# Row loads in three parts, square roots as powers on GpSimd, and a second row block split there, in a fused graph attention kernel

## The diff under test

The rows x are loaded in three parts, and the sums, means and differences of each bank of tiles are taken as it arrives; TensorE turns and multiplies the banks in an interleaved order. The bias and weight products of VectorE move behind the row norms. The adjacency's first part is loaded ahead of the attention weights. The memsets of q_ops move from GpSimd to VectorE, and the constant rows of k_ops from GpSimd to ScalarE. For the own rows, two ScalarE square roots become GpSimd powers (0.5 and -0.5), and the table loads around them are dropped. Of the second block of rows, ScalarE writes the float32 projection to memory on the chip, and GpSimd rounds it and subtracts, instead of ScalarE and VectorE out of the matmul's banks. Six adjacency exponential halves are now issued ahead of the high parts of the projections and four among them, where it was four and eight. Left out of the diff are new tensors, new semaphores and moved helper functions.

```diff
@@ -86,8 +86,8 @@
 LEAD = 4
 WARM_COLS = 4 * [BANK] + 5 * [2 * D] + 3 * [D] + 3 * [2 * D]
 EXTRA_SUMS = ((0, 2), (2, 6), (6, TILES))
-EXPS_AFTER = ((6,), (2, 5, 6))
-MAXIMA_AFTER = ((4, 4), (1, 3, 4))
+EXPS_AFTER = ((6,), (5,))
+MAXIMA_AFTER = 5
 EARLY_MAXIMA = 3
 EARLY_HALVES = 3
...
         @block.sync
         def _(sp):

-            sp.dma_start(x_rows[:], x.rearrange("(p t) d -> p t d", t=TILES)).then_inc(x_loaded, 16)
+            for b, t0, n in ROW_BANKS:
+                sp.dma_start(x_rows[:, t0:t0 + n, :], x.rearrange("(p t) d -> p t d", t=TILES)[:, t0:t0 + n, :]).then_inc(x_loaded[b], 16)
             sp.dma_start(w0_sb[:, 0:D], w0_t).then_inc(w0_loaded, 16)
             sp.dma_start(bias_b[:], bias.to_broadcast([P, D])).then_inc(bias_loaded, 16)
             sp.dma_start(adj_mine_sb, adj_mine.rearrange("(p t) r -> p t r", t=TILES)).then_inc(adj_mine_loaded, 16)
             sp.dma_start(mine_x[0:HALF, :, :], x_mine.rearrange("(s p) d -> p s d", s=2)).then_inc(mine_loaded, 16)
             sp.dma_start(carry_sb[:], carry.to_broadcast([P, 2 * Z])).then_inc(mine_loaded, 16)
-            sp.dma_start(wqk_sb, wqk.rearrange("p (w h j) -> p w h j", w=2, h=H)).then_inc(w_loaded, 16)
-            sp.dma_start(wv_sb, wv).then_inc(w_loaded, 16)
             for i, (t0, t1) in enumerate(((0, 4), (4, 8), (8, TILES))):
                 sp.dma_start(adj[:, t0:t1, :], adj_t.rearrange("(p t) n -> p t n", t=TILES)[:, t0:t1, :]).then_inc(adj_loaded[i], 16)
+                if i == 0:
+                    sp.dma_start(wqk_sb, wqk.rearrange("p (w h j) -> p w h j", w=2, h=H)).then_inc(w_loaded, 16)
+                    sp.dma_start(wv_sb, wv).then_inc(w_loaded, 16)
             sp.dma_start(wo_sb[:], wo.rearrange("p (h d) -> p h d", h=H)).then_inc(wo_loaded, 16)
             sp.dma_start(earlier_sb[:], earlier).then_inc(wo_loaded, 16)

...
                 k, p0, n = STORES[i]
                 r0 = BLOCKS[k][0] + p0
                 for w, (arr, width) in enumerate(((q_split, D), (k_split, D), (pair_split, D // 2))):
-                    sp.wait_ge(low_done, 5 * k + min(2 * w + 2, 5))
+                    sp.wait_ge((low_done, late_low_done)[k], min(2 * w + 2, 5))
                     sp.dma_start(arr[:, r0 * width:(r0 + n) * width].rearrange("r (p j) -> p r j", j=width),
...
-            pads = [buf[:, N:PADN] for buf in k_ops] + [buf[:].bitcast(F32) for buf in q_ops + pair_ops] + [buf[:] for buf in v_sb + part_max]
+            pads = [buf[:, N:PADN] for buf in k_ops] + [buf[:].bitcast(F32) for buf in pair_ops] + [buf[:] for buf in v_sb + part_max]
             for part in pads:
                 nc.gpsimd.memset(part, 0.0).then_inc(pads_set, 1)
-            nc.gpsimd.memset(o_t[:], 0.0).then_inc(o_pads_set, 1)
-            pool.wait_ge(xt_ready, len(ROW_BANKS))
+            nc.gpsimd.memset(root_power[:], 0.5).then_inc(powers_set, 1)
+            nc.gpsimd.memset(inverse_root_power[:], -0.5).then_inc(powers_set, 1)
+            pool.wait_ge(xt_ready, 1)
...
+            nc.gpsimd.memset(o_t[:], 0.0).then_inc(o_pads_set, 1)
+            pool.wait_ge(o_pads_set, 2)
...
             pool.wait_ge(w_loaded, 32)
             nc.gpsimd.tensor_tensor(wpair_sb[:], wqk_sb[:, 1, :, 1::2], wqk_sb[:, 1, :, 0::2], ALU.subtract).then_inc(wpair_ready, 1)
             pool.wait_ge(wpair_ready, 1)
-            for i, g in enumerate(GROUPS):
-                pool.wait_ge(pads_set, len(pads) + 3 * i)
-                for buf in k_ops:
-                    nc.gpsimd.memset(buf[g + SPLIT_ROWS:g + 2 * SPLIT_ROWS, 0:N].bitcast(F32), TWO_ONES).then_inc(pads_set, 1)
-            pool.wait_ge(pads_set, PADS)
-
-
             ts(ident_half[:], ident[:], 1.0, 1.0, ALU.mult, ALU.mult).then_inc(ident_half_set, 1)
...
-            for t in range(EARLY_SHIFTS, TILES):
+            def split_late_rows(c):
+
+                n, part = BLOCKS[1][1], stage[1][c // 2]
+                pool.wait_ge(high_done, 7 + c + 1)
+                whole = late_rows[c][0:n, :].rearrange("p (h j) -> p h j", j=D if c < 4 else D // 2)
+                ts(part[0:n, high_rows(c), :], whole, 1.0, 1.0, ALU.mult, ALU.mult).then_inc(late_high_done, 1)
+                pool.wait_ge(late_high_done, c + 1)
+                tt(part[0:n, low_rows(c), :], whole, part[0:n, high_rows(c), :], ALU.subtract).then_inc(late_low_done, 1)
+
+            for t in range(EARLY_SHIFTS, EARLY_MAXIMA):
                 shift_adj(t)
-                if t == EARLY_MAXIMA:
-                    pool.wait_ge(blocks_ready, Z)
-                if t >= EARLY_MAXIMA:
-                    split_adj(t - EARLY_MAXIMA)
-            for t in range(TILES - EARLY_MAXIMA, TILES):
+            pool.wait_ge(powers_set, 2)
+            M = slice(0, HALF)
+            pool.wait_ge(own_squared, 2)
+            pool.wait_ge(own_sums, 1)
+            squares = own_stat[M, at_own["un2"]:at_own["un2"] + 2, :]
+            ts(squares, squares, MIN_NORM * MIN_NORM, 1.0, ALU.max, ALU.mult).then_inc(squares_kept, 1)
+            pool.wait_ge(squares_kept, 1)
+            tt(own_stat[M, at_own["un"]:at_own["un"] + 2, :], squares, root_power[M], ALU.pow).then_inc(own_roots, 1)
+            pool.wait_ge(own_sums, 2)
+            tt(own_stat[M, at_own["r"], :], own_stat[M, at_own["un2"], :], inverse_root_power[M], ALU.pow).then_inc(own_roots, 1)
+            pool.wait_ge(own_roots, 2)
+            shift_adj(EARLY_MAXIMA)
+            pool.wait_ge(blocks_ready, Z)
+            for t in range(2):
+                split_adj(t)
+            shift_adj(EARLY_MAXIMA + 1)
+            for c in range(5):
+                shift_adj(EARLY_MAXIMA + 2 + c)
+                split_late_rows(c)
+            for t in range(EARLY_MAXIMA + 7, TILES):
+                shift_adj(t)
+            for t in range(2, TILES):
                 split_adj(t)
             pool.wait_ge(adj_split, TILES)
...
+
+            act.wait_ge(two_ones_set, 1)
+            for g in GROUPS:
+                for buf in k_ops:
+                    rows = slice(g + SPLIT_ROWS, g + 2 * SPLIT_ROWS)
+                    nc.scalar.activation(buf[rows, 0:N].bitcast(F32), two_ones[rows, :].to_broadcast([SPLIT_ROWS, N // 2]), ACT.Copy).then_inc(pads_set, 1)
...
                 square_bank(*bank)
-                if bank[0] == 1:
-                    load_table(ACT.Sqrt)
+            load_table(ACT.Sqrt)
...
             load_table(ACT.Exp)
             next_exp(EARLY_HALVES)
-            load_table(ACT.Sqrt)

             for s in range(2):
                 act.wait_ge(sup_ready, s + 1)
                 nc.scalar.activation(mine_sq[M, s, :], mine_sup[M, s, :], ACT.Square,
                                      accum_out=own_stat[M, at_own["un2"], s:s + 1]).then_inc(own_squared, 1)
-            act.wait_ge(own_squared, 2)
-            answer(own_stat[M, at_own["un"]:at_own["un"] + 2, :], own_stat[M, at_own["un2"]:at_own["un2"] + 2, :], ACT.Sqrt)
+            next_exp(1)
             answer(own("th"), own("rn"), ACT.Tanh)
-            answer(own("un"), own("un2"), ACT.Sqrt)
-            load_table(ACT.Exp)
+            next_exp(2)
             act.wait_ge(mine_turned, 1)
             act.wait_ge(mine_loaded, 32)
...
                 act.wait_ge(proj_done, 7 * k + c + 1)
                 src = bank_of(k, c)[0:n, :]
                 if c < 5:
-                    w = c // 2
-                    dst = stage[k][w][0:n, high_rows(c), :]
+                    dst = late_rows[c][0:n, :].rearrange("p (h j) -> p h j", j=D if c < 4 else D // 2) if k else stage[k][c // 2][0:n, high_rows(c), :]
                     src = src.rearrange("p (h j) -> p h j", j=D if c < 4 else D // 2)
...
             act.wait_ge(ones_set, 2)
-            next_exp(1)
             for k in range(2):
                 for c in range(7):
                     high_part(k, c)
...
+                    if (h, i) == (1, 0):
+                        act.wait_ge(late_low_done, 5)
...
             link(nc.vector.memset(o_ps[:], 0.0))
+            for buf in q_ops:
+                nc.vector.memset(buf[:].bitcast(F32), 0.0).then_inc(pads_set, 1)
             dve.wait_ge(stat_set, 1)
...
-            dve.wait_ge(x_loaded, 16)
-            for t in range(TILES):
-                ins = nc.vector.bn_stats(row_stats[A, t, :], x_rows[A, t, :])
-            link(ins)
-            link(tt(st("mean2"), row_stats[A, :, 1], row_stats[A, :, 4], ALU.add))
             for b, t0, n in ROW_BANKS:
-                stt(out=centred[A, t0:t0 + n, :], in0=st("mean2")[:, t0:t0 + n].unsqueeze(2).to_broadcast([ROWS, n, D]), scalar=-0.5,
-                    in1=x_rows[A, t0:t0 + n, :], op0=ALU.mult, op1=ALU.add).then_inc(rows_ready, 1)
+                dve.wait_ge(x_loaded[b], 16)
+                for t in range(t0, t0 + n):
+                    ins = nc.vector.bn_stats(row_stats[A, t, :], x_rows[A, t, :])
+                link(ins)
+                part = slice(t0, t0 + n)
```

(114 more changed lines are left out.)

## The computation

```python
h = jnp.maximum(_layernorm(x, axis=-1), 0.0)
x = x + _L0_gnn_ref(h, adj, L0_gnn_weight, L0_gnn_bias)
h = jnp.maximum(_layernorm(x, axis=-1), 0.0)
x = x + _L1_gnn_ref(h, adj, adj, L1_gnn_Wq, L1_gnn_Wk, L1_gnn_Wv, L1_gnn_Wo)

# _L0_gnn_ref (hyperbolic graph convolution, curvature 1)
mv = mobius_matvec(weight, x, C_IN)
res = proj(mv, C_IN)
hyp_bias = proj(expmap0(bias[None, :], C_IN), C_IN)
h = proj(mobius_add(res, hyp_bias, C_IN), C_IN)
xt = logmap0(h, C_IN)
support_t = adj @ xt
h = proj(expmap0(support_t, C_IN), C_IN)
xt = jax.nn.relu(logmap0(h, C_IN))
h = proj(expmap0(xt, C_OUT), C_OUT)

# _L1_gnn_ref (n = 1354 rows, d = 128 slices, h = 8)
q = (x @ Wq.T).reshape(d, n, h)
k = (x @ Wk.T).reshape(d, n, h)
v = (x @ Wv.T).reshape(d, n, h)
a = jnp.einsum('dnh,dmh->dnm', q, k) * scale
a = a + spatial_encoding + edge_encoding      # both are adj
a = jax.nn.softmax(a, axis=2)
out = jnp.einsum('dnm,dmh->dnh', a, v)
return out.reshape(n, h * d) @ Wo.T
```

## Baseline

| what | before |
|---|---|
| time, median of 3 runs | 404.09 us (404.05 to 404.74) |
| time of the profiled execution | 404.13 us |
| its span in the profile (slowest core) | 402.3 us |
| TensorE busy | 391.2 us (97%) |
| VectorE busy | 377.3 us (94%) |
| ScalarE busy | 363.5 us (90%) |
| GpSimd busy | 339.6 us (84%) |
| busy from 0 to 28 us: TensorE, VectorE, ScalarE, GpSimd | 24.4, 19.1, 13.8, 7.5 us |
| busy from 50 to 65 us: TensorE, VectorE, ScalarE, GpSimd | 13.3, 15.0, 14.4, 10.2 us |
| busy from 100 to 370 us: TensorE, VectorE, ScalarE, GpSimd | 269.9, 268.2, 266.8, 264.6 us |

### Profiler output for the unedited kernel

The page is one execution under the profiler, slowest core; times in us unless marked ns, Lnnn a source line. Parts: engine busy times, 40 slices in busy tenths (PEclk is TensorE's granted clock), DMA queues, the critical chain, the costliest instruction groups (busy, mean ns, idle before and its releaser), DMA issues. The chain is left out here.

```text
span 402.3 us, 9452 instructions; the slowest of 8 cores (401.2 to 402.3 us)
## 1 busy us (share of the span) xinstructions
PE 391.2 (97%) x3211; PEld 161.5 (40%) x3211; DVE 377.3 (94%) x933; ACT 363.5 (90%) x630; POOL 339.6 (84%) x284
## 2 busy tenths in 40 slices
PE   6999998999999999999999999999999999999997
PEld 2756943443333333333333333333333333333344
DVE  3888899899999999999999999999999999999783
ACT  1768899699999999999999999999999999998881
POOL 7005267399999999999999999999999999999991
PEclk9899999999999999999999999999999999999999
DMA  5999335611111101010201010101010101010100
GB/s 170 269 332 328 107 94 117 128 43 22 32 24 26 30 22 31 20 32 21 40 11 40 12 38 12 41 11 40 13 40 10 40 12 39 16 43 15 30 2 10
DMA packets 25181, 23.76 MB, mean 59 GB/s; under 512 B 18703, under 2 KB 21817, under 8 KB 24622
## 3 DMA queue, kind: packets, MB, share of 16 engines
q1 hardware_dynamic: 25134, 23.16, 22.4%
HBM read 19.55 MB, written 3.51 MB: 57 GB/s over the span
## 5 line engine op out<-in xcount | busy, mean ns | idle before, releaser
L614 POOL TENSOR_TENSOR ring<-ring,adj_sb 124x722 f32<-124x722 f32 x176 | 302.6, 1735 | 7.2 <-ACT ring L805 2.0
L805 ACT ACTIVATE ring<-t_ps 124x842 f32<-124x842 f32 (+1 forms) x176 | 146.5, 832 | 0.0
L1343 PE MATMUL o_ps<-ring,v_sb 124*9 124x339 f32 (+4 forms) x1408 | 133.1, 450 | 1.1 <-DVE o_sb L1072 0.7
L1035 DVE TENSOR_REDUCE part_max<-s_ps 128x1 f32<-128x510 f32 (+1 forms) x171 | 114.2, 668 | 0.9 <-PE s_ps L1287 0.6
L1044 DVE CUSTOM_DVE_ANT_0 diff<-s_ps,diff 128x422 f32<-128x422 f32 (+1 forms) x171 | 101.3, 592 | 1.1 <-ACT diff L749 0.6
L1315 PE MATMUL t_ps<-q_ops,k_ops 64*128 64x512 f16 (+1 forms) x440 | 101.0, 381 | 0.4 <-ACT ring L805 0.2
L749 ACT ACTIVATE diff<-s_ps 128x422 f32<-128x422 f32 (+1 forms) x171 | 90.3, 528 | 5.7 <-PE s_ps L1278 2.8
L1287 PE MATMUL s_ps<-k_ops,q_ops 63*128 63x510 f16 (+1 forms) x171 | 71.9, 421 | 0.0
L1278 PE MATMUL s_ps<-pair_ops,q_ops 63*128 63x422 f16 (+1 forms) x171 | 66.7, 390 | 0.2 <-ACT diff L749 0.2
L1296 PE MATMUL s_ps<-k_ops,q_ops 63*128 63x422 f16 (+1 forms) x171 | 62.2, 364 | 0.7 <-DVE part_max L1044 0.6
L1065 DVE TENSOR_TENSOR ring<-t_ps,adj_sb 124x512 f32<-124x512 f32 x88 | 60.2, 684 | 1.9 <-ACT t_ps L810 1.7
(11 more groups left out here) (212 smaller groups left out, 375.6 us busy)
## 6 DMA issues: line engine op xcount, KB each, us to landing
adj_sb<-in_adj_t SPq DMA_DIRECT2D x2, 2708.0 KB, 24.5
k_ops<-k_split SPq DMA_DIRECT2D x68, 42.3 KB, 2.0
q_ops<-q_split SPq DMA_DIRECT2D x32, 84.6 KB, 2.4
adj_sb<-in_adj_t SPq DMA_DIRECT2D x1, 2031.0 KB, 33.6
ring<-in_wqk SPq DMA_DIRECT2D x1, 1024.0 KB, 11.8
ring<-in_adj_mine SPq DMA_DIRECT2D x1, 1001.0 KB, 11.5
v_sb<-v_rows SPq DMA_DIRECT2D x17, 47.6 KB
o_cols<-o_sb SPq DMA_DIRECT2D x45, 11.9 KB
```

The costliest lines, as they stand in the source:

```text
L614: tt(probs[t][A, cols], probs[t][A, cols], adj[A, t, cols], ALU.mult).then_inc(pool_probs, 1)
L805: nc.scalar.activation(probs[i][A, first:EDGES[2]], pair_ps[A, first:EDGES[2]], ACT.Exp, scale=SCALE).then_inc(exp_done, 1)
L1035: nc.vector.reduce_max(part_max[h % 2][:, s, 1:2], max_ps(m)[0][2], AX_X).then_inc(singles_maxed, 1)
L1343: ins = mm(o_ps[32 * c:32 * c + VROW, at:at + w], v_sb[b][0:ROWS, t * VROW:(t + 1) * VROW], probs[t][0:ROWS, c0:c0 + w], start=t == 0, sto ...
```

## Forecast, written ahead of the run

The matmul loop runs with every engine nearly full, so the change can only move when it begins. Gains of 2.7 + 0 + 0.7 = 3.4 us took 404.1 to 400.7 us, between 398.4 and 403.0 us.

## On the chip

The kernel needs nearly the same time, 0.36% less.

| what | before | after |
|---|---|---|
| time, median of 5 runs | 404.09 us (404.05 to 404.74) | 402.79 us (401.81 to 402.96) |
| ratio, 95% interval | 1 | 0.9964 (0.9952 to 0.9975) |
| time of the profiled execution | 404.13 us | 402.79 us |
| its span (slowest core) | 402.3 us | 401.0 us |
| median span of the cores of each die | 401.6 and 401.9 us | 398.7 and 398.8 us |

What follows compares the result with a forecast made beforehand.

Steps and rivals of the forecast that it cites:

- The opening: Row statistics ahead of the loop: with three row loads VectorE starts earlier and the norms come near 12 us; 2.7 us gained.
- The own rows: Roots as GpSimd powers: four ScalarE table loads saved, mostly hidden, two hand-overs cost about that; 0, within 0.7 us.
- The second block: Second row block: VectorE loses five subtractions, 3.2 us; GpSimd gets them and becomes last to arrive; 0.7 us kept.
- The sum: Whole kernel: 2.7 + 0 + 0.7 = 3.4 us gained, from 404.1 to 400.7 us.
- The rival named for a slower time: Before the loop: GpSimd's power and 512-wide operations take twice the assumed time, near 405.5 us; slower by over 0.2%: 0.07.

## Looking back

### Why the prediction was half right

The main cause of the measured outcome: the change lengthened TensorE's idle wait ahead of the own rows' transposes from 0.87 to 1.77 us on the slowest core. The granted clock then fell to 1.2 GHz on two of eight cores while they ran the first projections (4.35 us instead of 2.82 us on the slowest), and the slowest core kept 1.3 us of a gain of 3 us that the median core of each die shows (401.6 and 401.9 us became 398.7 and 398.8 us). That core had also opened 1.1 us behind core 1, as it had before the change. The kernel of before with nothing but this wait lengthened to 1.77 us took 405.61 us instead of 404.09 us, and five of its cores lost their clock there. With the wait of the changed kernel filled by unread products no core did, and the kernel took 401.73 us instead of 402.79 us, with executions that overlap. A second loss lies on every core: with the two roots back on ScalarE instead of GpSimd the kernel took 400.39 us, and about 1.0 us of that is a shorter path.

- **The opening, predicted 2.7 us for row sums that start when the first third of the rows is there: right in kind, a little small.** The first rows were used at 4.1 us, just ahead of the 4.2 to 5 us that were estimated, and the root behind the norms came 2.3 us earlier. On the slowest core TensorE also worked slower in this stretch (four transposes of the first bank 1.03 us, 0.59 us on core 1), which put ScalarE's table load behind the norms.
- **The own rows, predicted 0 within 0.7 us because two hand-overs to GpSimd were to cost about what they save: the step that failed.** The stage by itself stayed within the bound (0.33 us longer), by luck, as it was made up of two larger terms. The powers took 1.03 and 0.70 us, and with the two roots back on ScalarE the stage was 1.0 us shorter. Against this, the memsets of k_ops no longer run on GpSimd beside it, and VectorE's small operations there took 0.17 us instead of 0.45 and 0.62 us. And what the stage leads to was put at nothing: the longer chain to the normed rows, and two short unread products fewer behind the own rows' adjacency products, widened TensorE's wait. The prediction priced the chain and not what an idle TensorE does to the clock of the products behind it, which was 1.6 us on a core that had opened in time (400.3 against 398.7 us).
- **The second block, predicted 0.7 us kept of the 3.2 us that VectorE no longer spends on subtractions: right in kind and about right in size.** GpSimd did become the last to arrive, 2.1 us behind the key weights, with late splits of 2.0 us each. From the first projection to the end the cores that kept their clock there gained 0.8 us over the kernel before. The move by itself is worth more: with the split alone put back on VectorE, cores that kept their clock took 399.9 to 400.4 us instead of 398.7 us. The end follows TensorE's first extra sum more closely than GpSimd (321.6 to 322.3 us lie between them on the cores before and after the change, with the change 0.3 us more than before), and with the change that sum comes ahead of GpSimd's first product of the loop.
- **The sum, 3.4 us.** It was formed from one core's rows. For a core that keeps its clock it nearly holds: 2.9 and 3.1 us came off the median cores of the two dies. As the time is that of the slowest of eight cores, a loss that hits two of them counts in full. That the 402.79 us still lay between 398.4 and 403.0 us is owed to the width of the range, and not to the mechanism, in which the clock had no place.
- **The rival named for a slower time** (powers and wide operations on GpSimd twice as dear, some 405.5 us) met a true weakness in the powers, which cost about 1.0 us against the roots, and no more. The wide operations took what was assumed: 2.0 us a late split, for an estimate of 2.1 us.

TensorE: Matmul & The Clock Gate of the Trainium skill says, in its section on HAM oscillation, that a TensorE that waits between short batches of products is set back to the lower clock. The traces agree in direction: 0.24 us of idle time ahead of the transposes, no core; 1.77 us, five of eight. Here it was a single wait and not a series. The same page of the Trainium skill says, in its section on what is actually happening, that the window in which TensorE's activity is watched runs freely and does not start anew with the kernel. That two, or five, and not all of eight cores fell after the same wait is in keeping with it, but no run here shows where in such a window a core was.

SBUF — State Buffer of the Trainium skill says, in the section on who interferes with whom, that a VectorE operation in a two-port mode and a GpSimd operation block each other for an entire instruction, and that tensor_scalar is among the operations that can enter such a mode. The rows agree with it as far as they go: the 0.45 and 0.62 us operations were of this kind, beside GpSimd's memsets, and neighbouring reciprocals took 0.16 us. No run here moved those memsets alone.

### What to carry to other kernels

Where a change makes an engine's chain ahead of TensorE longer or thins out the products that keep it occupied, work out TensorE's new idle time and look at what runs behind it, on every core: a wait that costs nothing by itself can halve the rate of the next matmuls on some cores, and a kernel is as slow as its slowest core. Compare the median core with the slowest one before looking for a cause in the changed lines. A transcendental of a few numbers is no bargain on an idle engine if it stands on the path: here two powers on GpSimd took 1.73 us, and with two roots on ScalarE, their table loads mostly hidden, the whole path was 1.0 us shorter.

### What was not expected of the hardware

- With an idle wait of 1.77 us on nearly every core, the clock fell on two of eight cores in one kernel and on five of eight in two others. Waits of 1.33 to 1.53 us near 24 us, on seven cores of the changed kernel, lowered none. A wait of 1.32 us was enough on one core elsewhere in a kernel, while 1.39 us did nothing on one core of the kernel before.
- On core 0 the granted clock reads 1.00 from 5 to 9 us, yet its matmuls there took nearly double what they took on core 1: four transposes 1.03 against 0.59 us, one unread full product 1.91 against 1.03 us. There the durations say more than the recorded clock.
- A power on GpSimd took 1.03 us for 91 x 4 numbers and 0.70 us for 91 x 2, while a maximum with a product over the same 91 x 4 numbers took 0.24 us.
